# Twelve linear-attention blocks before the first scoring, destination products inside the last table block, inputs kept by feature rows

**Profiler page.** How to read it: one execution, slowest core, us unless ns; L and a number is a source line. 1 busy time by engine, 2 the same in 40 slices (tenths; PEclk the granted TensorE clock), 3 DMA queues, 4 the chain that set the end, 5 groups by cost and what they waited for, 6 DMA issues and landing times.

```text
span 1177.1 us, 17794 instructions
## 1 busy us (share of the span) xinstructions
PE 974.7 (83%) x4784; PEld 733.4 (62%) x4785; DVE 715.8 (61%) x1628; ACT 558.9 (47%) x1331; POOL 481.4 (41%) x517
## 2 busy tenths in 40 slices
PE   2999999999967778777778777777787776999998
PEld 2877777777746666565656656566554552433787
DVE  2733222222246787787887878788878785777312
ACT  2144333333337656666665666666621224775220
POOL 3200000000775776777776777777702201333000
PEclk9799999999897999999998999999979897999699
DMA  7423333333363544545454454554421000000011
GB/s 252 123 84 124 124 124 124 124 124 124 133 199 119 176 144 126 179 141 177 141 160 143 143 179 142 152 166 145 143 91 54 23 1 0 0 0 0 1 46 64
DMA packets 53382, 132.78 MB, mean 113 GB/s; under 512 B 10595, under 2 KB 31713, under 8 KB 46818
## 3 DMA queue, kind: packets, MB, share of 16 engines
q0 software_dynamic: 20288, 57.31, 17.5%
q1 hardware_dynamic: 29342, 71.89, 16.2%
q10 hardware_dynamic: 3716, 3.15, 0.8%
HBM read 96.96 MB, written 35.35 MB: 112 GB/s over the span
## 4 chain that ended last, share of the span: by engine, by line
PE 60%; DVE 23%; issue 6%; ACT 5%; DVEq 4%; SPq 1%; DMA 1%; POOL 0%; ACTq 0%; POOLq 0%
PE bank L851 15%; PE bank L905 11%; DVE arena L1319 5%; PE bank L876 5%; PE bank L1134 4%; PE bank L890 4%; PE bank L840 3%; DVE work L1281 3%; DVE arena L1310 3%; DVE work L1289 2%; PE bank L1044 2%; DVEq L51 2%; PE bank L1051 2%; PE bank L946 2%; ACT work L738 2%
## 5 line engine op out<-in xcount | busy, mean ns | idle before, releaser
L475 POOL DMA_INDIRECT arena<-table,idxT x416 | 396.2, 952 | 152.4 <-issue 116.2
L1319 DVE TENSOR_TENSOR arena<-arena,bank 128x264 f32 x416 | 177.9, 428 | 72.4 <-PE bank L905 59.4
L851 PE MATMUL bank<-arena,spare 128*128 128x264 f32 x800 | 188.3, 388 | 2.4 <-ACT arena L564 2.4
L905 PE MATMUL bank<-arena,weights 128*128 128x264 f32 x544 | 157.4, 422 | 35.6 <-DVE arena L1319 22.4
L851 PEld LDWEIGHTS bank<-arena,spare 128*128 128x128 f32 x800 | 147.8, 190 | 26.5 <-ACT arena L564 3.7
L905 PEld LDWEIGHTS bank<-arena,weights 128*128 128x128 f32 x544 | 98.7, 202 | 55.7 <-DVE arena L1319 26.8
L876 PE MATMUL bank<-adst,work 128*128 x832 | 110.9, 291 | 21.8 <-issue 21.8
L1310 DVE TENSOR_TENSOR arena<-arena,bank 128x1024 f32<-128x1024 f32 x104 | 124.8, 1202 | 1.7 <-ACT arena L667 1.1
L876 PEld LDWEIGHTS bank<-adst,work 128*128 128x128 f32 x832 | 106.7, 208 | 30.1 <-issue 29.3
L1224 DVE COPY arena<-bank 128x264 f32<-128x264 f32 x100 | 43.2, 432 | 129.3 <-PE bank L851 129.3
L464 POOL TENSOR_TENSOR x_sb<-x_sb,bproj_b 128x6400 f32<-128x6400 f32 x1 | 13.8, 13757 | 234.1 <-PE bank L833 234.1
(11 more groups left out here) (271 smaller groups left out, 1494.3 us busy)
## 6 DMA issues: line engine op xcount, KB each, us to landing
dst_bc<-dstl SPq DMA_DIRECT2D x26, 1024.0 KB
table<-arena SPq DMA_DIRECT2D x25, 1056.0 KB, 3.9
arena<-table,idxT POOLq DMA_INDIRECT x416
xnT_kept<-spare SPq DMA_DIRECT2D x25, 128.0 KB, 1.7
x_sb<-in_x SPq DMA_DIRECT2D x1, 3072.0 KB
out<-spare SPq DMA_DIRECT2D x24, 128.0 KB, 1.7
arena<-xnT_kept SPq DMA_DIRECT2D x17, 128.0 KB, 2.6
arena<-in_L_gnn_W ACTq DMA_DIRECT2D x1, 2048.0 KB
```

The source lines that it names most:

```text
L475: g.indirect_dma_start(rows[:, g_ % 3, t, :], None, table_rows, bass.IndirectOffsetOnAxis(idxT[:, k:k + 1].bitcast(U32), 0)).then_inc(S(f" ...
L851: ins = mm(pb[2 + r % 2][:, 0:ROW], xnT[:, s, c, :], w_t[:, c, r, :], start=(c == 0), stop=(c == FC - 1))
L905: mm(sums[(u * SG + t) % 3][:, 0:ROW], oh[mo][:, t, :], rows[:, slot, t, :], start=True, stop=True).then_inc(S("msg_ps"), 1)
L1319: tt(at, at, sums[(u * SG + t) % 3][:, 0:ROW], ALU.add).wait_op(S("acc_added"), added_before, "sem-ge").then_inc(S("acc_added"), 1)
```

**Old kernel.**

| what | value |
| --- | --- |
| median of 3 runs | 1182.8 us (1179.77 to 1183.88) |
| profiled execution | 1179.02 us, span 1177.1 us |
| PE busy | 974.7 us (83%) |
| DVE busy | 715.8 us (61%) |
| ACT busy | 558.9 us (47%) |
| POOL busy | 481.4 us (41%) |
| chain that ended last | PE 60%, DVE 23%, issue 6%, ACT 5%, DVEq 4% |

**Reference program.**

```python
xn = _layernorm(x)
# edges: scores from a table of projected nodes, softmax over each destination, weighted sum
h_all = einsum('nf,rof->rno', xn, W)
scores = leaky_relu(h_all[type, src] . attn_src + h_all[type, dst] . attn_dst)
w = softmax of scores over the edges of one dst
gnn = segment_sum(h_all[type, src] * w, dst)
# linear attention over all nodes
q, k = elu(xn @ Wq.T) + 1, elu(xn @ Wk.T) + 1
context, k_sum = k.T @ v, k.sum(nodes)              # per head
mix = (q @ context / max(q . k_sum, 1e-6)) @ Wproj.T + bproj
x = x + gnn + mix
x = x + slice_attention(_layernorm(x))              # 64 slices, 8 heads
```

**Modification.**

`EARLY` goes from 8 to 12 blocks, with `POST` to match. The destination products of group 0 are issued inside the last table block, ahead of its last two relations, into banks 0 and 1. The transposed inputs are kept in DRAM as 256 feature rows of all nodes, so that a chunk is loaded by one transfer, and a block is stored in rows of 512 bytes. The context copies go from ScalarE (17 operations) to VectorE (8), straight from the bank. The first query and its `elu` are taken apart into two halves, with `breaks(0)` between them and banks 5 and 6. VectorE no longer waits for the stored table ahead of clearing `slice2`.

```diff
-    xnT_d = nc.dram_tensor("xnT_kept", (NB * P, FC * P), F32)
+    xnT_d = nc.dram_tensor("xnT_kept", (FC * P, NB * P), F32)
+    xnT_cols = xnT_d.ap().rearrange("(c p) n -> p c n", p=P)
...
-        EARLY = 8
-        POST = [(8, 13), (13, 18), (18, 25), (0, 8)]
+        EARLY = 12
+        POST = [(12, 18), (18, 25), (0, 12)]
...
             def store_rows(b, s):
-                sp.dma_start(xnT_d.ap()[ds(b * P, P), :], xnT[:, s, :, :].rearrange("p c n -> p (c n)")).then_inc(S("xnT_stored"), 16)
+                sp.dma_start(xnT_cols[:, :, ds(b * P, P)], xnT[:, s, :, :]).then_inc(S("xnT_stored"), 16)
...
             def load_xq(qn):
-                k = min(4, NB - qn * 4)
-                for j in range(k):
-                    b = qn * 4 + j
-                    sp.dma_start(xq[qn][:, :, j * P:(j + 1) * P], xnT_d.ap()[b * P:(b + 1) * P, :].rearrange("p (c n) -> p c n", c=FC)).then_inc(S(f"xq_here{qn % 2}"), 16)
+                k = min(4, NB - qn * 4) * P
+                sp.dma_start(xq[qn][:, :, 0:k], xnT_cols[:, :, qn * 512:qn * 512 + k]).then_inc(S(f"xq_here{qn % 2}"), 16)
...
# ScalarE, after the table
             act.wait_ge(S("ctx_ps"), 1)
-            own.link(s_.activation(ctx_sb[:, :, :], pb[7][:, 0:FC * (P + 1)].rearrange("p (c n) -> p c n", c=FC), ACT.Copy))
             stage_sums(0)
             stage_breaks(0)
+            act.wait_ge(S("xnT_stored"), 16 * NB)
+            elu_part(0, 0)
             take_breaks(0)
-            for c in range(FC):
-                for j in range(P // D):
-                    q = slice(D * j, D * j + D)
-                    own.link(s_.activation(ctxk[q, c, D * j:D * j + D], ctx_sb[q, c, D * j:D * j + D], ACT.Copy))
-                    ins = s_.activation(ctxk[q, c, P + j:P + j + 1], ctx_sb[q, c, P:P + 1], ACT.Copy)
...
-            act.wait_ge(S("xnT_stored"), 16 * NB)
-            elu_parts(0)
+            elu_part(0, 1)
             stage_sums(1)
...
# TensorE, in block_work of the table
+                    if r == R - 2 and last:
+                        pe.wait_ge(S("ad_taken"), NB + 1)
+                        for half in range(2):
+                            dst_scores(0, half)
...
# TensorE, after the table
-            pe.wait_ge(S("ad_taken"), NB + 1)
-            for k in range(2):
-                pe.wait_ge(S(f"tab_taken{k}"), NB * (R // 2) + 1)
+            query(0, 0)
             breaks(0)
-            for half in range(2):
-                dst_scores(0, half)
-            queries(0)
+            query(0, 1)
             sum_relations(0)
...
# VectorE, after the table
             dve.wait_ge(S("ctx_ps"), 1)
+            parts = pb[7][:, 0:FC * (P + 1)].rearrange("p (c n) -> p c n", c=FC)
+            for j in range(P // D):
+                q = slice(D * j, D * j + D)
+                cp(ctxk[q, :, D * j:D * j + D], parts[q, :, D * j:D * j + D])
+                ins = cp(ctxk[q, :, P + j:P + j + 1], parts[q, :, P:P + 1])
+            ins.then_inc(S("ctx_ready"), 1)
...
-            dve.wait_ge(S("tab_stored"), 16 * NB)
             v.memset(slice2, 0.0).then_inc(S("slice2_zeroed"), 1)
```

More of the change, by code:

```diff
@@ L182, in build @@
         slice2 = arena[:, NB * INNER - P:NB * INNER]
-        assert 3 * SG * ROW <= NB * INNER - P
+        assert max(3 * SG * ROW, a1 + 2 * R * ROW) <= NB * INNER - P
         att = sb("att", [P, 2, FC])
@@ L199, in build @@
         ctxk = sb("ctxk", [P, FC, P + 4])
-        ctx_sb = sb("ctx_sb", [P, FC, P + 1])
         spread = mixing([P, 1024])
@@ L358, in _ @@
             sp.wait_ge(S("xnT_ready"), NB)
-            sp.dma_start(xnT_d.ap()[FULL * P:NB * P, :], xnT[:, 0, :, :].rearrange("p c n -> p (c n)")).then_inc(S("xnT_stored"), 16)
+            sp.dma_start(xnT_cols[:, :, FULL * P:NB * P], xnT[:, 0, :, :]).then_inc(S("xnT_stored"), 16)
             sp.wait_ge(S("kv_ps"), NB)
@@ L607, in _, with elu_part @@
             block_work(FULL, 0, last=True)
+            def elu_part(qn, c):
+                n, bank = width(qn), pb[5 + c if qn == 0 else c]
+                act.wait_ge(S("q_ps"), qn * FC + c + 1)
+                s_.activation(qT[qn][:, c, 0:n], bank[:, 0:n], ACT.Relu).then_inc(S("qrelu_ready"), 1)
+                if qn > 0:
+                    act.wait_ge(S("q_ready"), (qn - 1) * FC + c + 1)
+                s_.activation(q_exp[:, c, 0:n], bank[:, 0:n], ACT.Exp).then_inc(S("qexp_ready"), 1)
             def elu_parts(qn):
-                n = width(qn)
                 if 0 < qn < EARLY // 4:
@@ L614, in elu_parts @@
                 for c in range(FC):
[L615 to L619, removed]
+                    elu_part(qn, c)
             def take_turned(b):
@@ L834, in transposes, with dst_scores @@
                 ins.then_inc(S("xnT_ps"), 1)
+            regs = [pe.alloc_register(f"pe_block{k}") for k in range(8)]
+            def dst_scores(n, half):
+                bs = load_blocks(pe, brow[0:1, ds(n * SG + half * 8, 8)], NB - 1, regs)
+                pe.wait_ge(S("ohT_ready"), n + 1)
+                pe.wait_ge(S("dsc_taken"), n * 2)
+                for t in range(half * 8, half * 8 + 8):
+                    ins = mm(pb[half if isinstance(n, int) and n == 0 else 2 + half][:, t % 8 * H * R:(t % 8 + 1) * H * R], ohT[:, t, :],
+                             adst[:, ds(bs[t % 8], 1), :].rearrange("p b k -> p (b k)"), start=True, stop=True)
+                ins.then_inc(S("dsc_ps"), 1)
             def block_work(b, s, last=False):
@@ L865, in _ @@
             block_work(FULL, 0, last=True)
[L869 to L878, removed]
             def breaks(n):
@@ L938, in turn, with query @@
                 send(13, 16)
+            def query(qn, c):
+                n = width(qn)
+                pe.wait_ge(S(f"xq_here{qn % 2}"), (qn // 2 + 1) * 16)
+                pe.wait_ge(S("q_ready"), max(qn - 1, 0) * FC + (c + 1 if qn else 0))
+                for f in range(FC):
+                    ins = mm(pb[5 + c if qn == 0 else c][:, 0:n], wqT[:, f, c * P:(c + 1) * P], xq[qn][:, f, 0:n], start=f == 0, stop=f == FC - 1)
+                ins.then_inc(S("q_ps"), 1)
             def queries(qn):
-                n, k = width(qn), min(4, NB - qn * 4)
-                pe.wait_ge(S(f"xq_here{qn % 2}"), sum(min(4, NB - q * 4) for q in range(qn % 2, qn + 1, 2)) * 16)
                 for c in range(FC):
[L944 to L947, removed]
+                    query(qn, c)
             def attend(b):
@@ L1288, in dst_scores @@
                 t8 = slice(half * 8, half * 8 + 8)
-                tt(sel[:, :, t8, :].rearrange("p r t h -> p t r h"), pb[2 + half][:, :].rearrange("p (t r h) -> p t r h", h=H, r=R),
+                tt(sel[:, :, t8, :].rearrange("p r t h -> p t r h"), pb[half if isinstance(n, int) and n == 0 else 2 + half][:, :].rearrange("p (t r h) -> p t r h", h=H, r=R),
                    tyoh[:, ds(n * SG + half * 8, 8), :].unsqueeze(3).to_broadcast([P, 8, R, H]), ALU.mult).then_inc(S("dsc_taken"), 1)
```

**Forecast.** The prediction took an in-order chain through TensorE and VectorE to bound the kernel before and after. It summed 1182.8 + 7 (early side) - 7.5 (late side) to about 1182 us, range 1175 to 1189.

**Effect.** The edit cost 4.4% of the run time.

The changed kernel takes 1233.32 us (median of 4, 1233.02 to 1233.5) against 1181.62 us before (median of 4): ratio 1.0437, 95% interval 1.0392 to 1.0483. It is slower by some 52 us, where about 1182 was forecast.

A forecast was written before the change was run, and what follows sets the result against it.

The forecast's parts named there:

- scoring, and with it the end of the edge loop, comes about 7 us later: Early side: the net of its terms delays the first scoring, and equally the edge loop's end, by about 7 us.
- The forecast's rival: Input loads beside the gathers land no earlier, late chunk worth only 10.7 us: 1187 us; slower was given 0.30.
- Ahead of the loop: Early side, up to the first scoring: earlier first attend, quicker second-chunk load and added third chunk net about 7 us later.
- all three terms: Early side: first attend about 2.5 us earlier, second chunk's load returning about 2.5 us, third chunk costing 12 us.
- The first attend: Early side: expected about 2.5 us earlier than 325.13, from a removed gap of some 2 us and overlapped context copies.
- The 32 destination products: Moved into the last table block, they would still take 7.09 us, since TensorE is busy there too.
- The single load of a chunk: Second chunk's query waited 4.27 us for inputs; one load instead of four should return about 2.5 us.
- The third chunk: Early attention: costs what the second did, 8.1 us from query end to sixth attend plus about 4 us query: 12 us.
- Behind the loop: Late side: four blocks fewer, less their remaining statistics and GpSimd's longer addition of early rows: net 7.5 us less.
- first to last addition of late blocks: Late side: four blocks fewer save 12.5 us, the span of four additions there.
- the statistics of four more early blocks: Late side: the four moved blocks' statistics remain, costing about 2.7 us.
- the stretch up to the first late addition: Late side: GpSimd's addition of early rows grows from 4.51 us by half, 2.25 us, while VectorE stands still.

**Why the prediction was wrong.**

The forecast was about 1182 us, the sum of 7 us lost ahead of the edge loop and 7.5 us won behind it. The measured time is 1233.3 us.

**The step that failed** is the one that moved the end of the edge loop by as much as its start: "scoring, and with it the end of the edge loop, comes about 7 us later". The loop's own length was taken as fixed because none of its instructions changes. It went from 550.2 to 610.8 us. The forecast's rival, early +10 and late -5.5 for 1187 us, did not contain this either.

**The main cause** is where VectorE's edge loop stands in VectorE's instruction stream. The change puts 29 more VectorE instructions ahead of it (four more blocks of attention and the context copies), so that the loop of 291 instructions starts at instruction 301 instead of 272. From there each of the six backward branches taken leaves VectorE idle for about 4 us (24.7 us in all) in front of the first operation of the body, with no wait that the profile shows, and the instruction queue moves 50 packets instead of 20. With 29 semaphore increments that nobody waits for put at the front of VectorE's stream, and nothing else changed, the kernel before took 1235.7 us (one execution) and showed 27.0 us of that idle time; with 99 of them in the changed kernel, which move the loop to 400, the idle time was gone and the kernel took 1175.35 us. The first of these two has nothing of the new layout, the twelve blocks or TensorE's longer stream and shows the loss; the second has all of them and does not. So they are not the cause.

That the idle time is spent on fetching instructions is read from the instruction queue: 33 packets in the six turns of the loop that begin with a taken branch, against 2 before, 3 with the 99 increments, and 32 in the kernel before with the 29. The Trainium skill bears on this: "Runtime: NRT & Kernel Launch", section "Instruction fetch mechanics", says that a taken branch whose target is not among the instructions held makes the engine fetch it before it can go on. The trace agrees, with these packets and about 4 us a branch. Why 301 is a bad place stays open: only three places were tried, and the two good ones, 272 and 400, were chosen 128 apart.

**Why about 4 us a branch became about 9.** The six turns took 431.45 us instead of 375.45, 9.3 us more each; the other 4.6 of the loop's 60.6 us lie ahead of the first of these turns and behind the last. TensorE waits for the stalled product (4.89 us at one branch) and then runs at the lower of its clock's two levels, 1.2 GHz: six messages took 3.00 us behind the stall and 1.50 us before it, and the granted clock over the 18.8 us from that branch on was 0.62, where the kernel before had 1.00. Over the six turns it was 0.84 of full speed instead of 0.97, and TensorE was 48 us busier on the same work. So the idle time of VectorE is less than half of the price (24.7 of 56.0 us); the rest goes with TensorE's lower clock, by these rows, as no run kept the stall and the clock apart.

**The terms that were forecast** add up to about what was measured at both ends, but in front of the loop that is luck.

- Ahead of the loop, +7 forecast, +6.0 measured. Of the 6.0 us, 2.7 arose ahead of the table stage: the products of the weights with the attention vectors took 13.81 us instead of 10.96, the granted clock of the first 50 us was 0.76 instead of 0.83, and the table's first product started at 60.96 instead of 58.31. With the loop moved by the 99 increments the table started at 58.19, and the first scoring was only 3.4 us later than before (355.10). Counted from the table's start, all three terms were mis-sized:
  - The first attend came 6.8 us earlier, not 2.5 (4.1 on the two executions' own times). The 32 destination products were said to take 7.09 us in the last table block as behind it. There they took 4.10 us: TensorE was busy up to them and at its higher clock (1.00), while behind the table it had idled 2.07 us and the granted clock was 0.66 over 310 to 325 us.
  - The single load of a chunk was worth 5.4 us, not 2.5: its query waited 0.62 us instead of 4.27, and ran in 3.70 us instead of 5.40.
  - The third chunk cost 15.5 us, not 12: from the attend behind the second query to the first scoring, 31.2 us instead of 15.7. Why it cost more was not followed up.
- Behind the loop, -7.5 forecast, -9.2 measured: first to last addition of late blocks 33.0 us for 13 instead of 46.7 us for 17 (-13.7, where -12.5 was forecast), the statistics of four more early blocks +2.7 as forecast, and the stretch up to the first late addition, which comes right behind GpSimd's addition to the early blocks, +1.8 where 2.25 was forecast (GpSimd's addition took 7.04 us for 12 blocks, 4.51 for 8).
- The slice stages became some 3 us shorter, which was not forecast and was not followed up.

What the change itself is worth shows when the loop stands well: with the 99 increments, ratio 0.9941 (0.9902 to 0.998) to the kernel before, a gain of some 7 us. The profiled execution of that kernel was the slowest of its ten (1178.97 us), and its edge loop was 9.3 us longer than before, 6 of them in the six turns: two of 64.6 us and one of 67.6 us where a clean one takes 61.6, against two of about 64.5 us before. The longer turns have a lower granted clock (0.85 and 0.92 against 1.00). Why TensorE's clock falls in some turns without a stall and not in others stays open.

**What to carry to other kernels.**

When a change adds or removes instructions ahead of a long loop, as here on VectorE, the loop may cost more though nothing in it changed: compare its time per turn, the idle time put down to "issue" at the first instruction behind the backward branch, and the packets of the instruction queue, before blaming the change. Try the same change with the loop moved by idle instructions put where the engine waits anyway; here 99 of them turned a loss of 52 us into a gain of some 7. And look at what a stall of one engine does to TensorE if TensorE waits through it: here a stall of about 4 us cost about 9, as TensorE came back at its lower clock.

**What the runs showed of the hardware that was not expected.**

- A loop of 291 VectorE instructions went back without a stall when it started at instruction 272 or 400 of the stream, and with about 4 to 5 us at each of six branches when it started at 301 (24.7 us in all in the changed kernel, 27.0 in the kernel before with 29 instructions added).
- With that stall of some 4 us a turn became about 9 us longer, and over the six turns TensorE's granted clock was 0.84 instead of 0.97.
- The same 32 matmuls took 4.10 us behind steady matmuls and 7.09 us behind a gap, with a granted clock of 1.00 and 0.66 around them: here moving work next to a busy stretch of TensorE made it cheaper, not only earlier.
